# A two-graph attention kernel: the second graph's sort and lists placed in the first edge loop, and the first normalization in two parts

## The chip, the cores and the metric

The kernel runs on one core of a Trainium2 chip. A core has five engines with queues of their own: PE (TensorE, matrix products and transposes into PSUM), DVE (VectorE), ACT (ScalarE), POOL (GpSimd, here mostly the issuer of indirect gathers) and SP (SyncE, here the issuer of all other transfers). They meet only through semaphores. The metric is the device time of one execution in microseconds (us), the median of several.

## The reference, cut to what matters

`x` has 6250 rows of 256 channels. Two layers follow one another, each added to `x`, and each works on a normalized copy of it. The first is a graph attention over 100000 edges that come sorted by destination; the second is a graph attention over 131072 edges in random order, whose result only picks two of four experts for each row.

```python
x = x + _L0_gnn_ref(_layernorm(x), stack([src, dst]), W, a_left, a_right)
x = x + _L0_ffn_ref(_layernorm(x)[None], W_gat, ..., edge_index)[0]

# first layer: 8 heads of 32 channels, a loop edge for every node added
Wh = (x @ W.T).reshape(N, H, C)
e = leaky_relu(e_left[src] + e_right[dst], 0.2)
e_exp = exp(e - segment_max(e, dst)[dst])
alpha = e_exp / (segment_sum(e_exp, dst)[dst] + 1e-16)
out = segment_sum(Wh[src] * alpha, dst)

# second layer: the same attention with 4 heads of 4 channels, then
scores = _layernorm(agg, ln_gamma, ln_beta).reshape(M, 4, 4).mean(1)
topk_s, topk_i = top_k(scores, 2)
out = sum over e of g[e] * (gelu(x @ W1[e] + b1[e]) @ W2[e] + b2[e])
```

## The kernel before

**Units.** Nodes are cut into 50 tiles of 125 rows. The edges, in order of destination, are cut into slots of 256 edges; a slot that crosses the border of a tile is taken once for each tile, so that a slot always adds into one tile. Eight slots are a group. The first graph (`GNN`) has 55 groups in 4 blocks of 128 slots, the second (`FFN`) 71 groups in 5 blocks. For each slot the kernel keeps a list: the source and destination number of each edge (`IDX`), the destination's place in the tile (`DL`), and the slot's tile (`TROW`).

**Setup, up to the first edge loop.** SP loads the second graph's edges, all of `x` (into `X`, 50 tiles by 256 columns, with 20 transfers) and weights, and writes zeros into two tables. DVE makes `x`'s row statistics and, after the last tile, one set of scales (`layer_scales`). ACT and PE then go through the 50 tiles: normalize, transpose, project; `stage_out` puts each into one of four buffers, from which SP writes `g_table`, the table that the edges gather from. The first tiles stand in a hardware loop (`Fori`), the later ones are written out.

Beside this, DVE sorts the second graph's 131072 keys, 1024 on each of 128 partitions, by a bitonic network of 17 levels. Level n has n steps, 153 in all, and a step is a min and a max over the keys. Levels 11 to 17 also compare across partitions: for these PE transposes the keys in four 128x128 blocks for each half (`sort_switch`), ACT copies them back, and the reverse. There are 14 such switches. The keys lie in `KA` and `KB`, in the space `LOOP` that the edge loop later uses. Then `rows_below` and the lines after it count the slots of every tile for both graphs, POOL fetches 128 rows of sources and of destinations for each of the nine blocks, DVE unpacks each block (L1329 to L1344), PE turns it and ACT copies it into `IDX`, `DL` and `TROW`, SP stores two of its forms in memory. When all nine are done DVE raises `lists_ready`, on which the first loop waits.

**The first edge loop** (`loop(GNN)`). Five programs run a group apart. In each group POOL issues 16 gathers (L665, one of sources and one of destinations for each slot, into one of two buffers); before slot s it waits until PE has used slot s of the group two back. ACT packs the gathered logits (`EC`, L800), PE adds them up (L980), ACT copies the result (`XS`, L804), and DVE makes the softmax weights (`softmax`, from L1396 on: scale, two scans, subtract). ACT takes the exponent, PE transposes the weights (L993). Then eight slots follow: DVE selects (L1362), weighs (L1373) and adds PE's sum of two slots back (L1386); PE multiplies (L1010, 272 columns) and builds the next group's node terms (L970); ACT moves a tail of each sum (L774) and feeds the node terms (L766). Slots 6 and 7 of a group come after the next group's softmax. The sums go round four PSUM banks (`op_bank`). The loop is a `Fori` with two groups in its body, three groups ahead of it and two behind.

**After it.** The ends of runs are merged, node weights are made, and DVE adds the layer's result to `X` in ten chunks, with the statistics of the second normalization in three parts. Then come 50 more tiles, the second edge loop with the experts' products in it, a second merge, and the weighing of the outputs.

## Time and profile before

| what | us |
|---|---|
| time, median of 3 runs | 3418.77 (3417.49 to 3421.46) |
| time of the profiled execution | 3424.01 |
| its span in the trace | 3421.9 |
| setup, up to the first gather of the first loop | 383.7 |
| first loop, first gather to the last gather's end | 1131.5 (383.7 to 1515.2) |
| up to the first gather of the second loop | 1761.6 |
| last gather of the second loop begins | 3228.6 |

The trace shows one execution. Its span is 2.1 us shorter than that execution's device time, which lies 5.2 us above the median. A busy row of an engine says how long its instructions ran; what stands in square brackets behind a row of the timeline is how long the engine had been idle, and what ended that. The granted clock (PEclk) is a share of TensorE's full 2.4 GHz, so that 0.50 is 1.2 GHz.

### The profile page before, as it was taken

Reading aid. Unit: us, or ns where it says so; the run is one execution under the profiler, and the core shown is the slowest. Engines: PE = TensorE matmul, PEld = TensorE weight load, DVE = VectorE, ACT = ScalarE, POOL = GpSimd, SP = SyncE. Lnnn points to the kernel's source line nnn. Section 1 sums busy time; section 2 is a strip of 40 time slices with the busy share of each in tenths; the row PEclk is TensorE's granted clock in tenths of the full one; section 3 lists DMA queues with packets and bytes.
Section 4 is the critical chain, followed back from the end, with each engine's and each line's share of the span. In section 5 each row is a group of like instructions: output and inputs, shape, how many; then the busy total and the mean of one; then the engine's idle time right before and its main releaser. Section 6 shows DMA issues by size and latency. Waiting matters only on the chain.

```text
span 3421.9 us, 57102 instructions
## 1 busy us (share of the span) xinstructions
PE 2362.1 (69%) x10441; PEld 1616.6 (47%) x10441; DVE 1976.8 (58%) x5031; ACT 1177.7 (34%) x3626; POOL 2011.5 (59%) x2064
## 2 busy tenths in 40 slices
PE   2752377777777777771546888888888889888820
PEld 1431244444444444441435666666666666666520
DVE  8687466666666666666913444444444444444459
ACT  1431133333333333330323444444444444444410
POOL 1000577777777777750037777777777777777500
PEclk9565588888888889885557999999999999999955
DMA  7102444444444444433342222222222222222259
GB/s 199 36 22 48 122 136 132 131 134 132 133 136 133 134 131 133 131 99 78 90 78 43 55 58 54 53 53 54 53 58 57 55 53 53 53 53 54 46 118 267
DMA packets 251424, 312.79 MB, mean 91 GB/s; under 512 B 105388, under 2 KB 196912, under 8 KB 251178
## 3 DMA queue, kind: packets, MB, share of 16 engines
q1 hardware_dynamic: 171402, 177.20, 19.1%
q0 software_dynamic: 79808, 133.69, 18.0%
q14 instruction: 196, 1.61, 0.1%
q8 instruction: 18, 0.29, 0.0%
HBM read 255.31 MB, written 54.14 MB: 90 GB/s over the span
## 4 chain that ended last, share of the span: by engine, by line
POOL 32%; PE 25%; issue 14%; DVE 12%; DMA 3%; ACT 2%; ACTq 1%; DVEq 1%; SPq 1%; POOLq 0%
POOL LOOP L665 32%; PE BANK L1010 16%; PE BANK L970 5%; DVE X L1623 2%; PE BANK L980 1%; DVE FW L1400 1%; DVE RM L1402 1%; PE BANK L935 1%; PE BANK L1029 1%; DVE LOOP L1543 1%; DVE XLR L1396 1%; ACTq L765 1%; ACT XS L804 1%; DVE LOOP L1373 1%; DMA LOOP<-g_table,IDXB 1%
## 5 line engine op out<-in xcount | busy, mean ns | idle before, releaser
L665 POOL DMA_INDIRECT LOOP<-f_table,IDXB x1136 | 1122.0, 988 | 351.2 <-issue 344.1
L665 POOL DMA_INDIRECT LOOP<-g_table,IDXB x880 | 847.9, 964 | 300.2 <-issue 265.6
L1010 PE MATMUL BANK<-LOOP 128*128 128x96 f32 (+1 forms) x4032 | 946.3, 367 | 70.2 <-DVE LOOP L1386 48.3
L1010 PEld LDWEIGHTS BANK<-LOOP 128*128 128x128 f32 x4032 | 665.0, 207 | 277.4 <-issue 144.2
L1396 DVE SCALAR_TENSOR_TENSOR XLR<-XS 32x256 f32<-32x256 f32 (+1 forms) x126 | 52.7, 418 | 743.2 <-ACT XS L804 743.2
L774 ACT ACTIVATE LOOP<-BANK 32x24 f32<-32x24 f32 (+1 forms) x1008 | 268.6, 272 | 543.5 <-PE BANK L1010 531.6
L1019 PE MATMUL BANK<-BODY,LOOP 128*128 (+1 forms) x1088 | 397.5, 486 | 0.0
L766 ACT ACTIVATE LOOP<-ERS 125x12 bf16 (+1 forms) x1008 | 218.2, 217 | 407.8 <-issue 383.2
L1386 DVE TENSOR_TENSOR LOOP<-LOOP,BANK 125x24 f32 x568 | 100.8, 177 | 407.4 <-ACT LOOP L774 340.3
L1373 DVE TENSOR_TENSOR LOOP<-LOOP,BANK 128x512 f32<-128x512 f32 x440 | 297.4, 676 | 0.2 <-ACT LOOP L817 0.2
L980 PE MATMUL BANK<-IDF,EC 128*32 128x128 f32 (+1 forms) x504 | 90.7, 309 | 232.1 <-ACT EC L800 232.1
L1029 PE MATMUL BANK<-LOOP,IDX 128*125 128x256 f32 x816 | 247.9, 432 | 0.0
L970 PE MATMUL BANK<-LOOP 125*64 125x256 bf16 x1320 | 218.3, 283 | 41.5 <-ACT LOOP L766 32.0
L1362 DVE TENSOR_TENSOR LOOP<-ROW,DLB 128x256 f32<-128x256 f32 x568 | 238.9, 421 | 2.4 <-issue 0.2
L1029 PE MATMUL BANK<-LOOP,DL 128*125 128x256 f32 x816 | 231.7, 410 | 0.0
L1386 DVE TENSOR_TENSOR BODY<-BODY,BANK 125x272 f32 x440 | 190.7, 433 | 62.3 <-ACT LOOP L774 55.3
L1019 PEld LDWEIGHTS BANK<-BODY,LOOP 128*128 128x128 f32 x1088 | 185.2, 190 | 70.0 <-issue 0.6
L993 PE MATMUL BANK<-IDF,WL 64*128 64x64 f32 (+1 forms) x252 | 55.3, 307 | 213.5 <-DVE WL L1406 203.3
L970 PEld LDWEIGHTS BANK<-LOOP 125*64 125x64 bf16 x1320 | 115.1, 110 | 179.4 <-issue 92.6
L980 PEld LDWEIGHTS BANK<-IDF,EC 128*32 128x32 f32 (+1 forms) x504 | 52.3, 130 | 291.8 <-ACT EC L800 290.4
L1029 PEld LDWEIGHTS BANK<-LOOP,IDX 128*125 128x125 f32 x816 | 167.9, 213 | 43.7 <-issue 17.0
L649 POOL DMA_INDIRECT LOOP<-g_src_rows,CIDX x4 | 4.0, 990 | 312.1 <-DVEq L1318 305.3
(265 smaller groups left out, 3009.3 us busy)
## 6 DMA issues: line engine op xcount, KB each, us to landing
LOOP<-local_rows SPq DMA_DIRECT2D x126, 512.0 KB
y_rows<-ELR SPq DMA_DIRECT2D x68, 375.0 KB
LOOP<-f_table,IDXB POOLq DMA_INDIRECT x1136
BODY<-y_rows SPq DMA_DIRECT2D x18, 896.0 KB
LOOP<-g_table,IDXB POOLq DMA_INDIRECT x880
g_table<-LOOP SPq DMA_DIRECT2D x50, 128.9 KB
LOOP<-y_rows SPq DMA_DIRECT2D x7, 896.0 KB
cont_table<-BODY SPq DMA_DIRECT2D x10, 595.0 KB
```

The lines of the kernel that those rows point to most:

```text
L665: pool.indirect_dma_start(out=R[gat][:, a.r, k, s, 0:gat.W0], out_offset=None, in_=table[gat], in_offset=bass.IndirectOffsetOnAxis(ap=IDXB ...
L766: act.activation(TBS[gat][0:NT, a.q, s, :, gat.H * s:gat.H * (s + 1)], ERS[0:NT, bass.ds(t, 1), :, 0:gat.H].squeeze(1), ACT.Copy).then_inc ...
L774: act.activation(EV[gat][96:P, s, :], BANK[96:P, op_bank(gat, s), o:o + gat.W], ACT.Copy).then_inc(sums_out, 1)
L970: last = pe.matmul(BANK[0:gat.HS, a.q % LTN, 0:SLOT], TBS[gat][0:NT, a.q, s, c, :], ST[gat][0:NT, a.st, s * SLOT:(s + 1) * SLOT], start=(s ...
L980: last = pe.matmul(BANK[0:gat.HS, a.q % LTN, k * P:(k + 1) * P], EC[:, k, 0:gat.HS], IDF[:, :], start=False, stop=True, skip_group_check=True)
L1010: last = pe.matmul(BANK[:, op_bank(gat, s), 0:n], S[:, s % 4, k, :], rows, start=(k == 0), stop=(k == 1))
L1019: last = pe.matmul(BANK[:, 4 + f % 2, 0:UT * NT].rearrange("p (j n) -> p j n", n=NT), W1S[:, u.e, k, f * P:(f + 1) * P], XTA[:, bass.ds(u. ...
L1029: last = pe.matmul(BANK[0:NT, 6 + j // 2, j % 2 * D:(j % 2 + 1) * D], HH[f][:, j * NT:(j + 1) * NT], W2S[:, u.e, f, :], start=(f == 0), st ...
L1362: dve.tensor_tensor(S[:, s % 4, :, :], row.unsqueeze(1).to_broadcast([P, 2, P]), DLB[:, a.q, s, :].unsqueeze(2).to_broadcast([P, 2, P]), A ...
L1373: dve.tensor_tensor(rows, rows, w, ALU.mult).then_inc(messages, 1)
L1386: dve.tensor_tensor(acc, acc, BANK[0:NT, op_bank(gat, s), o:o + gat.W], ALU.add).then_inc(sums_added, 1)
L1396: dve.scalar_tensor_tensor(XLR[0:n, :], XS[0:n, :], SLOPE, XS[0:n, :], ALU.mult, ALU.max).then_inc(lrelu_done, 1)
```

## The change

**Order of the setup.** SP loads the first layer's weights first, then `x`, then the second graph's edges. The first graph's slots are counted and its rows named right after that (`name_rows(0, GNN)`), ahead of `x`'s statistics. The first scales are made in two parts (`X_PARTS`, tiles 0 to 9 and 10 to 49). PE and ACT go through the tiles without sort switches among them; the lists of the first graph's 4 blocks are turned and copied after tiles 28, 32, 36 and 40, out of PSUM banks 0 to 3. POOL clears `BODY` (13600 columns, where it was 10240, and DVE 3360 at the end) after the zeros are written and `b1` has been turned.

**The sort.** Levels 1 to 7 (28 steps) stay in the setup, after the first graph's lists. One more step reads `KA` and writes into `X` (`KAX`, `KBX`), once all tiles are projected. The other 124 steps stand in the first loop, 1 to 4 for each of groups 0 to 45, just ahead of that group's softmax on DVE (`SORT_STEPS`; 3 steps in 27 groups, 4 in groups 32, 37 and 43). The 14 switches stand in 14 of these groups: PE transposes one half after the group's second sum and the other after its fifth, ACT copies each behind its third and sixth, all through one bank (4), and DVE's next step waits for both copies. All steps now take whole rows of keys (`full_step`, two instructions of 128x512), where the steps from level 10 on took halves.

**The second graph's lists.** Group 46 unpacks the sorted keys and counts rows, SP writes them out, group 47 names the rows, and groups 49 to 53 each do one block: two more gathers at the start of POOL's group, DVE's unpacking ahead of the softmax, five transposes on PE, five copies on ACT, two stores on SP.

**The loop itself** is written out for all 55 groups. The sums go round three banks (5 to 7). After it SP loads tiles 0 to 34 of `x` again into `X` (`KEPT`), with 14 transfers, and DVE waits for them before the first chunk.

```diff
+    sizes = [[3] * 8 + [2]]
+    for level in range(ROW_BITS + 1, ALL_BITS + 1):
+        k = level - ROW_BITS
+        sizes.append([[1], [2], [3], [2, 2], [3, 2], [3, 3], [3, 2, 2]][k - 1])
+        sizes.append([3, 3, 2, 2] if k < 5 else [4, 3, 3])
...
+SORT_STEPS, SWITCHES, SORT_END = plan_sort()
+FIRST_BLOCK = SORT_END + 3
+BLOCK_AT = {FIRST_BLOCK + b: b for b in range(FFN.NB)}
...
-                with eng.Fori(1, (gat.NG - 3) // 2) as i:
-                    step(i, 1, False, False)
-                    step(i, 2, False, False)
-                for o in (gat.NG - 2, gat.NG - 1):
+                for o in range(3, gat.NG):
...
-            return 4 + s % 4 if gat is GNN else 2 + s % 2
+            return 5 + (a.g + s) % 3 if gat is GNN else 2 + s % 2
...
+                with sp.Fori(0, FIRST_LISTS // 4 + 1) as i:
+                    for r in range(4):
+                        table_rows(i, r)
+                for b in range(GNN.NB):
+                    store_lists(GNN, b)
+                    for r in range(4):
+                        table_rows(FIRST_LISTS // 4 + 1 + b, r)
...
+                sp.wait_ge(list_turned, GNN.NB + 2 * FFN.NB)
+                for t in range(0, KEPT, XL):
+                    in_two(sp, X[0:NT, t:t + XL, :], x_tiles[:, t:t + XL, :], x_reloaded)
...
+            for b in range(GNN.NB):
+                fetch_rows(GNN, b)
             pool.memset(TBS[GNN][:, :, :, :, :], 0.0).then_inc(blocks_cleared, 1)
+            pool.wait_ge(zeros_written, 16 * 42)
+            pool.wait_ge(weights_turned, 2)
+            pool.memset(BODY[:, :], 0.0).then_inc(body_cleared, 1)
...
+            for b in range(GNN.NB):
+                four(FIRST_LISTS // 4 + b, 4, True)
+                copy_lists(b)
...
+                        if gat is GNN and n in (1, 4):
+                            if o in SWITCHES:
+                                sort_switch(SWITCHES[o], n // 4)
...
+            for b in range(GNN.NB):
+                unpack_lists(GNN, b)
+            sort_to(1, LOOP_LEVEL)
+
             dve.wait_ge(staged, TILES)
             split_terms(ELR[0:NT, :, GH:2 * GH], GH)
+            sort_step(steps_before(LOOP_LEVEL))
...
+                    if gat is GNN:
+                        for done in SORT_STEPS.get(o, ()):
+                            sort_step(done)
+                        if o == SORT_END:
+                            unpack_sorted()
+                            rows_below(1, ADJF, FLF[:, :], P, EPP // SLOT)
+                        if o == SORT_END + 1:
+                            name_rows(1, FFN)
+                            set_edges(FFN)
+                        if o in BLOCK_AT:
+                            unpack_lists(FFN, BLOCK_AT[o])
                     softmax(gat, a)
```

On DVE at the border of two groups in the first loop, before: the sum of the old group's slot 3 is added to `BODY`, and the softmax of the next group follows at once.

```order
L1386 TENSOR_TENSOR BODY<-BODY,BANK 125x272
L1396 SCALAR_TENSOR_TENSOR XLR<-XS 64x256
L1400 SCALAR_TENSOR_TENSOR FW<-PENB,XLR 64x256
L1402 SCALAR_TENSOR_TENSOR RM<-PENB,FW 64x256
L1404 TENSOR_TENSOR FW<-XLR,RM 64x256
```

The same place after the change, ahead of a group with three steps: six instructions on the keys in `X` stand between the add (L1483) and the softmax (L1493).

```order
L1483 TENSOR_TENSOR BODY<-BODY,BANK 125x272
L1290 TENSOR_TENSOR X<-X 128x512
L1291 TENSOR_TENSOR X<-X 128x512
L1290 TENSOR_TENSOR X<-X 128x2x256
L1291 TENSOR_TENSOR X<-X 128x2x256
L1290 TENSOR_TENSOR X<-X 128x4x128
L1291 TENSOR_TENSOR X<-X 128x4x128
L1493 SCALAR_TENSOR_TENSOR XLR<-XS 64x256
```

Nothing else moved on DVE there; the softmax comes six instructions later in its queue.

On PE in one group of the first loop, before, from the logits (L980) on: weights back (L993), sums of slots 6 and 7 of the old group (L1010 x4), then node terms (L970) and sums in turn.

```order
L980 MATMUL BANK<-IDF,EC 64x128 x2
L993 MATMUL BANK<-IDF,WL 128x128 x2
L1010 MATMUL BANK<-LOOP 128x272 x4
L970 MATMUL BANK<-LOOP 64x256 x3
L1010 MATMUL BANK<-LOOP 128x272 x2
L970 MATMUL BANK<-LOOP 64x256 x3
L1010 MATMUL BANK<-LOOP 128x272 x2
L970 MATMUL BANK<-LOOP 64x256 x6
L1010 MATMUL BANK<-LOOP 128x272 x2
```

After it, in a group with a switch (L1083, L1096, L1113 and L1073 are the four lines above): two times four transposes of keys (L1033).

```order
L1083 MATMUL BANK<-IDF,EC 64x128 x2
L1096 MATMUL BANK<-IDF,WL 128x128 x2
L1113 MATMUL BANK<-LOOP 128x272 x4
L1033 MATMUL BANK<-IDF,X 128x128 x4
L1073 MATMUL BANK<-LOOP 64x256 x3
L1113 MATMUL BANK<-LOOP 128x272 x2
L1073 MATMUL BANK<-LOOP 64x256 x3
L1113 MATMUL BANK<-LOOP 128x272 x2
L1073 MATMUL BANK<-LOOP 64x256 x6
L1113 MATMUL BANK<-LOOP 128x272 x2
L1033 MATMUL BANK<-IDF,X 128x128 x4
```

The transposes stand between sums in 14 of the 55 groups, and nowhere in the setup any more.

## Rows read from the trace of the kernel before

**Rows 1.** Stages: start:end, length, busy (instructions) by engine, PEclk, DMA share, GB/s.

```profile
76.90:137.00 60.10, 48.48 (x112) 30.47 (x113) 41.04 (x66) 23.73 (x76) 0.00 (x0) 0.50 0.15 47
...
383.70:1540.00 1156.30, 837.96 (x3410) 514.42 (x3410) 771.91 (x1650) 355.23 (x1153) 847.92 (x880) 0.85 0.47 131
```

**Rows 2.** Timeline of DVE, one sort step: start, length, line, operation.

```profile
57.82 0.69 DVE L1204 TENSOR_TENSOR LOOP<-LOOP 128x512 f32<-128x512 f32 x1 [0.25 <-DVE NMR L1147]
58.43 0.69 DVE L1205 TENSOR_TENSOR LOOP<-LOOP 128x512 f32<-128x512 f32 x1
59.25 0.69 DVE L1204 TENSOR_TENSOR LOOP<-LOOP 128x512 f32<-128x512 f32 x1
```

**Rows 3.** Timeline of PE and ACT: projections of the setup's tiles.

```profile
64.64 1.18 PE L933 MATMUL BANK<-LOOP 128*125 128x272 f32 x4 [0.69 <-ACT LOOP L712]
...
68.74 1.18 PE L933 MATMUL BANK<-LOOP 128*125 128x272 f32 x4 [0.69 <-ACT LOOP L712]
...
93.67 2.17 PE L933 MATMUL BANK<-LOOP 128*125 128x272 f32 x4 [0.59 <-ACT LOOP L712]
...
106.47 2.17 PE L933 MATMUL BANK<-LOOP 128*125 128x272 f32 x4 [0.59 <-ACT LOOP L712]
```

**Rows 4.** Timeline of ACT: the fifth tile (tile 4) is staged.

```profile
76.87 0.18 ACT L718 ACTIVATE ELR<-BANK 125x16 f32 x1 [7.77 <-DMA g_table<-LOOP]
```

**Rows 5.** Timeline, end of the setup: first node-term split, last memset, first gather.

```profile
374.67 0.37 DVE L1154 CAST ERS<-ELR 125x400 bf16<-125x400 f32 x1
...
377.83 2.86 DVE L1350 MEMSET BODY<- 128x3360 f32 x1 [0.77 <-DVE ERS L1158]
...
383.73 0.94 POOL L665 DMA_INDIRECT LOOP<-g_table,IDXB  x1 [16.66 <-issue]
```

**Rows 6.** Timeline of DVE: two blocks of lists in a row begin.

```profile
323.91 0.15 DVE L1329 TENSOR_SCALAR C<-TCOL 128x1 f32<-128x1 f32 x1 [4.75 <-DMA LOOP<-g_dst_rows,CIDX]
...
328.50 0.15 DVE L1329 TENSOR_SCALAR C<-TCOL 128x1 f32<-128x1 f32 x1
```

**Rows 7.** ACT, 324 to 384, by form: instructions, busy, mean ns | idle before.

```profile
L758 ACT ACTIVATE IDX<-BANK 128x128 int32<-128x128 f32 x14 | 4.0, 289 | 65.0 <-PE BANK L1109 65.0
```

**Rows 8.** Waits of DVE, 430 to 1520: total us, times, longest.

```profile
DVE XLR L1396 <- ACT XS L804: 279.3, 53, 7.9
```

**Rows 9.** Groups of instructions, 384 to 1540: busy, mean ns | idle before.

```profile
L665 POOL DMA_INDIRECT LOOP<-g_table,IDXB x880 | 847.9, 964 | 300.2 <-issue 265.6 <-PE BANK L1010 34.6
```

**Rows 10.** Timeline of DVE: the softmax of two groups in a row begins.

```profile
966.24 0.42 DVE L1396 SCALAR_TENSOR_TENSOR XLR<-XS 64x256 f32<-64x256 f32 x1 [5.18 <-ACT XS L804]
...
986.77 0.42 DVE L1396 SCALAR_TENSOR_TENSOR XLR<-XS 64x256 f32<-64x256 f32 x1 [5.11 <-ACT XS L804]
```

**Rows 11.** Timeline: gathers of POOL beside the two scans of DVE.

```profile
987.28 0.68 DVE L1400 TENSOR_TENSOR_SCAN FW<-PENB,XLR 64x256 f32<-64x256 bf16 x1
987.42 1.30 POOL L665 DMA_INDIRECT LOOP<-g_table,IDXB  x1 [0.30 <-issue]
988.00 0.68 DVE L1402 TENSOR_TENSOR_SCAN RM<-PENB,FW 64x256 f32<-64x256 bf16 x1
```

**Rows 12.** Timeline of PE: four transposes at the low clock, four products at the high.

```profile
179.17 1.12 PE L956 MATMUL BANK<-IDF,LOOP 128*128 128x128 f32 x4 [6.11 <-DVE LOOP L1191]
...
985.68 0.65 PE L980 MATMUL BANK<-IDF,EC 128*64 128x128 f32 x4 [0.81 <-ACT EC L800]
```

**Rows 13.** Timeline of ACT: the packing of two groups in a row, the first late.

```profile
840.09 0.31 ACT L800 ACTIVATE EC<-LOOP 128x128 f32<-128x128 f32 x1 [1.66 <-DMA LOOP<-g_table,IDXB]
...
861.68 0.31 ACT L800 ACTIVATE EC<-LOOP 128x128 f32<-128x128 f32 x1
```

**Rows 14.** Timeline of SP's queue: the first transfers after the first loop.

```profile
1541.22 0.42 SPq L583 DMA_DIRECT2D LOOP<-cont_rows  x1
1575.45 3.15 SPq L374 DMA_DIRECT2D LOOP<-cont_table  x2
```

**Rows 15.** Timeline of SP's queue: the twenty transfers that load `X`.

```profile
2.80 21.86 SPq L374 DMA_DIRECT2D X<-in_x  x20
```

More of the change, by code:

```diff
@@ L437, in units_of @@
                     Unit(i, n - 1) if n >= 1 else None)
-        def steps_before(level):
-            return sum(range(1, level))
         def half_of(k, h):
@@ L569, in step @@
                             store_outputs(units_of(gat, i, o)[1])
+                        if gat is GNN and o == SORT_END:
+                            sp.wait_ge(f_sorted, 1)
+                            for k, rows in enumerate((f_src_rows, f_dst_rows)):
+                                sp.dma_start(rows[0:F_EDGES // SLOT, :].rearrange("(p r) e -> p (r e)", p=P), KBX[k].bitcast(i32)).then_inc(f_rows_ready, 16)
+                        if gat is GNN and o in BLOCK_AT:
+                            store_lists(FFN, BLOCK_AT[o])
                         if not is_last:
@@ new lines, in copy_lists @@
+            def copy_lists(n):
+                act.wait_ge(list_turned, n + 1)
+                g0 = n * P
+                w = min(P, GNN.SLOTS - g0)
+                for k in range(2):
+                    act.activation(IDX[:, g0:g0 + w, k], BANK[:, n % 2, k * P:k * P + w], ACT.Copy)
+                    act.activation(DL[:, g0:g0 + w, k], BANK[:, n % 2, (2 + k) * P:(2 + k) * P + w], ACT.Copy)
+                act.activation(TROW[0:1, g0:g0 + w], BANK[0:1, 2 + n % 2, 0:w], ACT.Copy).then_inc(list_copied, 1)
@@ new lines, in copy_f_lists @@
+            def copy_f_lists(b, half):
+                g0 = FFN.G0 + b * P
+                w = min(P, FFN.SLOTS - b * P)
+                act.wait_ge(list_turned, GNN.NB + 2 * b + half + 1)
+                if half == 0:
+                    act.activation(TROW[0:1, g0:g0 + w], BANK[0:1, 4, 2 * P:2 * P + w], ACT.Copy)
+                    act.activation(IDX[:, g0:g0 + w, 0], BANK[:, 4, 0:w], ACT.Copy)
+                    act.activation(IDX[:, g0:g0 + w, 1], BANK[:, 4, P:P + w], ACT.Copy).then_inc(list_copied, 1)
+                else:
+                    act.activation(DL[:, g0:g0 + w, 0], BANK[:, 4, 0:w], ACT.Copy)
+                    act.activation(DL[:, g0:g0 + w, 1], BANK[:, 4, P:P + w], ACT.Copy).then_inc(list_copied, 1)
@@ new lines, in turn_f_lists @@
+            def turn_f_lists(b, half):
+                n = GNN.NB + b
+                pe.wait_ge(list_unpacked, n + 1)
+                pe.wait_ge(list_copied, GNN.NB + 2 * b + half)
+                if half == 0:
+                    pe.transpose(BANK[0:1, 4, 2 * P:3 * P], TCOL[:, n:n + 1], IDF[:, :])
+                for k in range(2):
+                    last = pe.transpose(BANK[:, 4, k * P:(k + 1) * P], LF[FFN][:, n % 2, half, k * P:(k + 1) * P], IDF[:, :])
+                last.then_inc(list_turned, 1)
@@ L1009, in sums @@
                     n = gat.W if gat is GNN else 4 * gat.W
-                    last = pe.matmul(BANK[:, op_bank(gat, s), 0:n], S[:, s % 4, k, :], rows, start=(k == 0), stop=(k == 1))
+                    last = pe.matmul(BANK[:, op_bank(gat, a, s), 0:n], S[:, s % 4, k, :], rows, start=(k == 0), stop=(k == 1))
                 last.then_inc(slot_sums, 1)
@@ L1385, in add_sums @@
                 o = 0 if gat is GNN else s % 4 * gat.W
-                dve.tensor_tensor(acc, acc, BANK[0:NT, op_bank(gat, s), o:o + gat.W], ALU.add).then_inc(sums_added, 1)
+                dve.tensor_tensor(acc, acc, BANK[0:NT, op_bank(gat, a, s), o:o + gat.W], ALU.add).then_inc(sums_added, 1)
             def select_nodes(gat, a):
```

459 lines of the change are left out of this document (238 added, 221 removed).

## The prediction

> **What bounds the kernel now.** I read the views in this order: the stages, the chain of waits of the first loop, the timeline of one group, and the timeline of the setup. All sums are made against the profiled execution (3424.0 us, span 3421.9), which lies 5.2 us above the median of the runs; the last line is the median's.
>
> The setup lasts 383.7 us. After its first 77 us PE, ACT and the transfers all have room: in 76.9 to 137.0 the DMA engines are 15% busy [rows 1]. DVE sorts. A step is two instructions of 0.69 us, the second 0.61 us after the first, and the next step begins 1.43 us after the first one [rows 2]. 153 such steps are 219 us, and the nine blocks of lists come behind the sort, 4.6 us each (323.91 to 328.50) [rows 6]. So the setup is DVE's.
>
> The first loop is bound by two chains of nearly the same length. One is PE's and DVE's: a softmax begins every 20.53 us [rows 10]. The other is POOL's: 880 gathers, 847.9 us busy, and 300.2 us idle before them, of which 16.7 are ahead of the first [rows 5, 9]; that makes 1131.4 us, or 20.57 for each of 55 groups. A gather takes 0.96 and the gap behind it is 0.30 at the least [rows 9, 11], so 16 of them are 20.2 us, and POOL has only about 20 us of other waiting in the whole loop. DVE has a hole in each group: 279.3 us in 53 groups, 5.3 us each, all ahead of the softmax, while it waits for the logits [rows 8].
>
> **The change, part by part.**
>
> *Setup.* With 28 steps (40 us) on DVE, the 50 tiles set the end. Their start doesn't move: tile 4 is staged at 76.87, because the table's first rows leave SP's queue only behind the loads and the zeros [rows 4], and the change moves the same bytes ahead of them. From there the low clock's pace is (106.47 - 93.67)/4 = 3.20 us a tile [rows 3]; the granted clock of that stretch is 0.50, 1.2 GHz [rows 1]. 45 more tiles end at 76.9 + 144 = 221. Four list blocks come in between: five transposes (four are 1.12 [rows 12], so 1.4) and then five copies (0.29 each [rows 7], 1.4), with no tile copied meanwhile: 4 x 2.8 = 11, so 232. Then the split of the node terms (374.67 to 377.06, 2.4), one sort step (1.4), and from there to the first gather as now (380.69 to 383.73, 3.0) [rows 5]: the loop starts at 239. The memset of 2.9 us leaves that path. DVE can't be later: its third block waits for the first to be turned, after tile 28 (about 157), the fourth for the second, after tile 32 (about 172); add 4.6 and 40 and it is free at 217. POOL's larger memset falls at about 144, where DVE waits anyway. **Minus 145.** Bounds: if the lists' bursts lift the clock for the last 26 tiles, these go at (68.74 - 64.64)/2 = 2.05 [rows 3], 30 less, of which DVE's 217 lets 15 to 25 through; the other way, a block could cost a whole tile more, plus 13.
>
> *Sort steps in the loop, on DVE.* 27 groups have three steps, 4.3 us, and 16 have fewer: they fit in the hole of 5.3 [rows 2, 8]. Three have four, 5.7: plus 0.4 each. A block of lists is 4.6 [rows 6] and fits too; groups 46 and 47, whose few operations I take at the same, as well. The cover is thin: it is gone as soon as the steps start a microsecond late. DVE's part: 1 to 2 us.
>
> *Switches, on PE and ACT.* The transposes stand in PE's queue between sums, and the sums are the chain. Four take 1.12 at the low clock; at the high one the nearest row is four products of the same 128 columns in 0.65 [rows 12]. The first four come right after the idle stretch, the other four later: 1.12 + 0.65 = 1.8, times 14 = 25 us (ends: 18 and 31). The blocks add 5 x 5 transposes, 5 us. ACT's copies stand behind a sum's tail and ahead of the next node terms; I take 4 us in all (0 to 14). Three banks in place of four cost nothing: the add that PE must now wait for stands in DVE's queue ahead of the weighing that PE waits for already. PE's chain: 2 + 25 + 5 + 4 = 36.
>
> *POOL.* Ten more fetches are 10 x 1.25 = 12.5 us. And the gathers get a neighbour. Where one begins under a scan, which reads two tiles of SBUF, it lasts longer: it begins at 987.42, the scan ends at 987.96, 0.54 later, and it takes 1.30 instead of 0.95 [rows 11]. So it is held until about 0.18 before the scan's end, and then goes, though the next scan starts 0.04 later. The sort's min and max also read two tiles of SBUF and last as long. A gather that is let go at 0.51 in a step starts its successor 1.25 later, 0.33 into the next step, which is held again until 0.51: gathers and steps fall in step, 1.43 instead of 1.25 each. 124 steps x 0.18 = 22 us. POOL's chain: 12.5 + 22 + 1 = 36. Ends: 13 and, with the whole 0.51 each time, 76.
> The Trainium skill (SBUF — State Buffer, "Who interferes with whom") says the same of DVE instructions with two SBUF inputs against a GpSimd instruction that reads SBUF, but adds, as inferred, that tensor_tensor doesn't stall descriptor generation, which needs the write side. By that the 22 us would be nothing and POOL's chain 13; the row above is of a scan, so it speaks against it only by likeness.
>
> *Both chains together.* Each grows by 36. They overlap where both are long at once; POOL's extra is spread over 46 groups, PE's sits in 22. I take 36 plus a quarter of the other, **plus 45**; ends 25 (no port cost) and 72 (nothing overlaps).
>
> *The loop written out.* SP, POOL, DVE, ACT and PE lose a jump in every second group. Each engine has idle time elsewhere in its group except the two chains, and what is left of POOL's and PE's is at most the 20 us of waiting above. I take 0, between minus 5 and plus 3.
> The Trainium skill (Runtime: NRT & Kernel Launch, "Instruction fetch mechanics") says that a taken branch can force a fetch before execution goes on, and straight code streams; by it the loop would gain up to those 5 us. No row here shows a stall at the jump.
>
> *After the loop.* SP issues 14 loads behind that of the run ends (1541.22) and has nothing to do until 1575.45 [rows 14]. Twenty such loads took 21.9 us to issue [rows 15], so 14 take 15. Cover: 34 us of merging. 0, and 5 if the data land late. The second loop and all behind it are unchanged.
>
> Sum: 3424 - 145 + 45 = 3324, less 5 for the median: **3319**.
>
> **The rivals.**
>
> *A. The clock takes its share.* Once the packing was 1.66 us late, for its gathers, and the next came 21.59 us after it, where 20.5 is usual: the wait cost 1.1 us again [rows 13]. If POOL keeps PE waiting like that in most of 46 groups, it is up to 50 us more: 3340 to 3370. For it: POOL's chain becomes the longer one in non-switch groups. Against: the wait there would be half a microsecond, not 1.6.
>
> *B. The tiles run at the high clock.* The setup ends 20 to 25 us earlier: about 3296. For it: PE gets bursts of transposes among tiles that it lacks in 76.9 to 137.0 [rows 1]. Against: in that stretch PE is 81% busy and stays at 0.50.
>
> *C. Slower: the gathers are shut out.* If the port passes from one instruction of the sort to the next without a gap, a gather waits for the whole run of steps. POOL then loses all 124 x 1.43 = 177 us: 3419 - 145 + 177 + 13 = 3464. It decides from where a step costs POOL more than (145 - 13)/124 = 1.06 us. For it: the second instruction begins before the first ends (0.61 against 0.69) [rows 2]. Against: the gather at 987.42 was let in between two scans that stand 0.04 apart [rows 11].
>
> *D. It does less than it says.* DVE's steps start late, since they wait for ACT's last copies, and the hole no longer covers them: 1.5 us in each of 46 groups, 70 us instead of 45: 3345. Its range lies within A's.
>
> **How the numbers follow.** Forecast, 3300 to 3340: 0.50. A and D, 3340 to 3385: 0.25. B, 3275 to 3300: 0.15. Over 3385 but faster: 0.04. C, slower: 0.05, and 0.01 within 0.2% (which is about what can be told from no change). The range 3280 to 3380 leaves out about 0.16. Faster 0.94, same 0.01, slower 0.05.
>
> **What would show it.** The first gather of the loop at 239 (227 to 252). PE's pace among tiles 3.2 us at a granted clock of 0.50. Gathers that begin under the sort at 1.1 to 1.3 us, their starts 1.43 apart; a mean over the loop of 0.99 instead of 0.964. Groups of 21.3 us on average, those with a switch at about 22, the five with blocks at 22.8, POOL's 16 gathers and two fetches. DVE's wait for the logits down from 5.3 to about 1 us in groups with three steps. The loop, first gather to last, at 1177. The prediction is wrong if the tiles start before 77, if DVE and not PE ends the setup, or if the packing waits for its gathers by more than a microsecond in most groups.

## The result and the profile after

| what | before, us | after, us |
|---|---|---|
| median | 3418.13 (3416.91 to 3421.46) | 3280.07 (3275.35 to 3283.12) |
| profiled execution, span | 3424.0, 3421.9 | 3279.8, 3278.0 |
| setup, up to the first gather | 383.7 | 209.8 |
| first loop, first gather to last one's end | 1131.5 | 1164.7 |
| from there to the second loop's first gather | 246.4 | 246.4 |
| second loop, up to the start of its last gather | 1466.9 | 1463.4 |
| the rest | 193.4 | 193.7 |

The ratio is 0.9594, with a 95% interval of 0.9581 to 0.9608: 138 us less, where 100 were forecast. The stages say where. The setup gave 173.9 (forecast 145), the first loop took 33.2 (forecast 45), the second loop gave 3.5 (forecast 0), and what lies behind the first loop didn't move. The forecast also took 5 off for the profiled execution of before, which lay that far above its median; the one of after lies on its median.

**The setup.** PE's timeline of the changed kernel, at both ends of the stretch in which the tiles are written out (tile 24 is the row at 139.64, tile 40 the one at 177.05):

```profile
136.46 2.17 PE L1009 MATMUL BANK<-LOOP 128*125 128x272 f32 x4 [0.51 <-ACT LOOP L769]
...
139.64 2.18 PE L1009 MATMUL BANK<-LOOP 128*125 128x272 f32 x4 [0.18 <-ACT LOOP L769]
...
142.66 1.71 PE L1009 MATMUL BANK<-LOOP 128*125 128x272 f32 x4 [0.42 <-ACT LOOP L769]
...
145.20 1.18 PE L1009 MATMUL BANK<-LOOP 128*125 128x272 f32 x4 [0.62 <-ACT LOOP L769]
...
147.22 1.18 PE L1009 MATMUL BANK<-LOOP 128*125 128x272 f32 x4 [0.62 <-ACT LOOP L769]
148.24 0.27 PE L1048 MATMUL BANK<-IDF,LOOP 128*128 128x128 f32 x1
...
177.05 1.18 PE L1009 MATMUL BANK<-LOOP 128*125 128x272 f32 x4 [0.81 <-ACT LOOP L769]
...
187.99 2.07 PE L1009 MATMUL BANK<-LOOP 128*125 128x272 f32 x4 [0.79 <-ACT LOOP L769]
...
191.07 2.17 PE L1009 MATMUL BANK<-LOOP 128*125 128x272 f32 x4 [0.59 <-ACT LOOP L769]
```

Two rows 3.2 us apart are two tiles at the low clock, as in [rows 3]. With tile 25, the second one written out (the first expectation below miscounts it as 24), the projections begin to fall from 2.18 to 1.18, and the tiles come every 2.02. That is 5.6 us ahead of the first turned lists (L1048 at 148.24). 11 us into the second hardware loop (the row at 187.99) they slow down, and from 191.07 on they take 2.17 again. The view of stages, columns as in [rows 1], gives the granted clock of these stretches and of the first loop:

```profile
76.90:142.66 65.76, 50.98 (x122) 31.54 (x122) 12.90 (x42) 26.23 (x86) 10.29 (x6) 0.53 0.18 55
142.66:187.99 45.33, 30.64 (x141) 21.49 (x141) 32.03 (x68) 27.90 (x101) 7.74 (x1) 0.99 0.45 111
187.99:203.00 15.01, 12.02 (x26) 7.04 (x26) 13.22 (x21) 4.84 (x17) 0.00 (x0) 0.50 0.15 44
209.80:1374.50 1164.70, 854.35 (x3483) 528.35 (x3483) 939.33 (x1978) 366.77 (x1211) 880.46 (x890) 0.84 0.49 134
```

The end of the setup, where DVE's last step of level 7 and PE's last tile come in together, and the first gather:

```profile
201.86 0.69 DVE L1291 TENSOR_TENSOR LOOP<-LOOP 128x512 f32<-128x512 f32 x1
203.01 0.37 DVE L1254 CAST ERS<-ELR 125x400 bf16<-125x400 f32 x1 [0.46 <-ACT LOOP L776]
...
209.80 0.95 POOL L725 DMA_INDIRECT LOOP<-g_table,IDXB  x1 [59.40 <-issue]
```

**The first loop.** POOL's groups of instructions from 209 to 1376 (as [rows 9]), and DVE's wait for the logits from 260 to 1360 (as [rows 8]):

```profile
L725 POOL DMA_INDIRECT LOOP<-g_table,IDXB x880 | 870.6, 989 | 340.6 <-issue 310.1 <-PE BANK L1113 29.2 <-DMA IDXB<-IDX 1.2
L697 POOL DMA_INDIRECT X<-f_src_rows,CIDX x5 | 5.0, 1000 | 1.5 <-issue 1.2 <-PE BANK L1113 0.3
L697 POOL DMA_INDIRECT X<-f_dst_rows,CIDX x5 | 4.9, 976 | 1.5 <-issue 0.9 <-PE BANK L1113 0.6
```

```profile
DVE XLR L1493 <- ACT XS L872: 86.3, 48, 5.0
```

Of POOL's idle time 59.4 us lie ahead of its first gather. What is left, 281.2, is the usual 0.30 behind each gather, six gaps of about 2.4 us and one of 0.9: POOL waits for nobody. Its gathers are 22.7 us longer than before (870.6 against 847.9), and the ten fetches with their gaps are 12.9. DVE's wait has fallen from 5.3 us a group to 1.8, and ahead of groups 3 to 45 to between 0.5 and 1.1 in 23 of the 24 with three steps.

How a gather meets the sort, DVE and POOL together in one group with two steps (L1290 is the min, L1291 the max):

```profile
735.64 0.69 DVE L1290 TENSOR_TENSOR X<-X 128x512 f32<-128x512 f32 x1 [0.29 <-ACT X L805]
735.78 1.37 POOL L725 DMA_INDIRECT LOOP<-g_table,IDXB  x1 [0.30 <-issue]
736.25 0.69 DVE L1291 TENSOR_TENSOR X<-X 128x512 f32<-128x512 f32 x1
737.07 0.69 DVE L1290 TENSOR_TENSOR X<-X 128x512 f32<-128x512 f32 x1
737.46 1.12 POOL L725 DMA_INDIRECT LOOP<-g_table,IDXB  x1 [0.31 <-issue]
737.68 0.68 DVE L1291 TENSOR_TENSOR X<-X 128x512 f32<-128x512 f32 x1
738.88 0.95 POOL L725 DMA_INDIRECT LOOP<-g_table,IDXB  x1 [0.30 <-issue]
```

The first gather begins 0.55 before the min's end and takes 0.42 longer than 0.95. In the whole loop some 125 gathers begin under a min or a max of the sort (L1290, L1291, L1301, L1302); they are 22.6 us longer than 125 times 0.945. 316 begin under a select (L1459) or a weighing (L1470), which read one tile from SBUF and one from PSUM: 0.95 each, nothing added.

**After the loop.** SP's queue, the reload of `X` and the next transfer behind it (as [rows 14]):

```profile
1401.07 14.71 SPq L416 DMA_DIRECT2D X<-in_x  x14
1435.19 3.24 SPq L416 DMA_DIRECT2D LOOP<-cont_table  x2
```

### The profile page after: what moved, and what is told of

It is laid out like the page before. It is cut to its first block, busy times and chain, and to the rows that moved or that the text cites. A ratio compares the mean times of both kernels' runs of the same rounds, so it can differ in the third digit from the quotient of the medians.

```text
span 3278.0 us, 52930 instructions
## 1 busy us (share of the span) xinstructions
PE 2353.3 (72%) x10441; PEld 1613.0 (49%) x10441; DVE 1945.0 (59%) x4868; ACT 1176.9 (36%) x3627; POOL 2033.8 (62%) x2064
## 4 chain that ended last, share of the span: by engine, by line
POOL 33%; issue 12%; DVE 8%; PE 8%; DMA 3%; ACT 1%; SPq 0%; POOLq 0%; DVEq 0%; ACTq 0%
POOL LOOP L725 33%; PE BANK L1113 4%; DVE X L1734 2%; PE BANK L1011 1%; PE BANK L1073 1%; DVE LOOP L1653 1%; PE BANK L1132 1%; DMA LOOP<-g_table,IDXB 1%; PE BANK L1190 1%; DMA LOOP<-y_rows 0%; DMA LOOP<-f_table,IDXB 0%; DVE STAT L1660 0%; DVE BODY L1653 0%; PE BANK L1083 0%; DMA LOOP<-cont_table 0%
## 5 line engine op out<-in xcount | busy, mean ns | idle before, releaser
L725 POOL DMA_INDIRECT LOOP<-g_table,IDXB x880 | 870.6, 989 | 340.6 <-issue 310.1
L1113 PE MATMUL BANK<-LOOP 128*128 128x96 f32 (+1 forms) x4032 | 955.0, 370 | 72.7 <-DVE LOOP L1483 42.1
L1113 PEld LDWEIGHTS BANK<-LOOP 128*128 128x128 f32 x4032 | 667.0, 208 | 283.9 <-issue 130.0
L1493 DVE SCALAR_TENSOR_TENSOR XLR<-XS 32x256 f32<-32x256 f32 (+1 forms) x126 | 52.6, 417 | 545.1 <-ACT XS L872 545.1
L1483 DVE TENSOR_TENSOR LOOP<-LOOP,BANK 125x24 f32 x568 | 100.9, 178 | 404.1 <-ACT LOOP L842 331.1
L1470 DVE TENSOR_TENSOR LOOP<-LOOP,BANK 128x512 f32<-128x512 f32 x440 | 297.8, 677 | 0.2 <-ACT LOOP L885 0.2
L1083 PE MATMUL BANK<-IDF,EC 128*32 128x128 f32 (+1 forms) x504 | 93.7, 317 | 233.6 <-ACT EC L868 233.6
L1073 PE MATMUL BANK<-LOOP 125*64 125x256 bf16 x1320 | 223.9, 288 | 37.6 <-ACT LOOP L834 28.2
L1483 DVE TENSOR_TENSOR BODY<-BODY,BANK 125x272 f32 x440 | 191.1, 434 | 88.1 <-ACT LOOP L842 83.2
L1459 DVE TENSOR_TENSOR LOOP<-ROW,DLB 128x256 f32<-128x256 f32 x568 | 239.1, 421 | 5.7 <-PE BANK L1113 3.6
L1073 PEld LDWEIGHTS BANK<-LOOP 125*64 125x64 bf16 x1320 | 117.5, 112 | 171.3 <-issue 104.3
L1096 PE MATMUL BANK<-IDF,WL 64*128 64x64 f32 (+1 forms) x252 | 57.6, 318 | 200.8 <-DVE WL L1503 187.2
L1083 PEld LDWEIGHTS BANK<-IDF,EC 128*32 128x32 f32 (+1 forms) x504 | 53.6, 133 | 293.9 <-ACT EC L868 292.2
L1459 DVE TENSOR_TENSOR LOOP<-BANK,DLB 128x256 f32<-128x256 f32 x440 | 183.7, 417 | 1.7
```

The costliest lines, as they stand in the source:

```text
L725: pool.indirect_dma_start(out=R[gat][:, a.r, k, s, 0:gat.W0], out_offset=None, in_=table[gat], in_offset=bass.IndirectOffsetOnAxis(ap=IDXB ...
L1073: last = pe.matmul(BANK[0:gat.HS, a.q % LTN, 0:SLOT], TBS[gat][0:NT, a.q, s, c, :], ST[gat][0:NT, a.st, s * SLOT:(s + 1) * SLOT], start=(s ...
L1083: last = pe.matmul(BANK[0:gat.HS, a.q % LTN, k * P:(k + 1) * P], EC[:, k, 0:gat.HS], IDF[:, :], start=False, stop=True, skip_group_check=True)
L1113: last = pe.matmul(BANK[:, op_bank(gat, a, s), 0:n], S[:, s % 4, k, :], rows, start=(k == 0), stop=(k == 1))
L1459: dve.tensor_tensor(S[:, s % 4, :, :], row.unsqueeze(1).to_broadcast([P, 2, P]), DLB[:, a.q, s, :].unsqueeze(2).to_broadcast([P, 2, P]), A ...
L1470: dve.tensor_tensor(rows, rows, w, ALU.mult).then_inc(messages, 1)
```

## The experiments

Stages are of each one's profiled execution; ratios are against the kernel before on the same chip, with their 95% intervals.

| kernel | first gather | first loop | second loop | median | ratio |
|---|---|---|---|---|---|
| r0_before | 381.2 | 1130.6 | 1468.2 | 3417.1 | 1.0002 (0.9993 to 1.0012) |
| b1_unrolled | 379.4 | 1135.7 | 1457.1 | 3412.3 | 0.9977 (0.9968 to 0.9986) |
| r0_after | 215.3 | 1166.0 | 1459.7 | 3277.0 | 0.9594 (0.9581 to 0.9606) |
| s1_straight | 189.7 | 1166.0 | 1461.1 | 3256.8 | 0.9521 (0.9498 to 0.9544) |
| s2_early | 205.6 | 1171.7 | 1462.1 | 3270.1 | 0.9542 (0.9502 to 0.9582) |
| s3_both | 186.7 | 1166.9 | 1459.3 | 3259.9 | 0.9524 (0.9493 to 0.9555) |
| u1_one_part | 199.3 | 1165.6 | 1456.8 | 3269.5 | 0.9555 (0.9528 to 0.9582) |
| l1_turns_twice | 208.7 | 1179.8 | 1460.6 | 3291.7 | 0.9622 (0.9604 to 0.9640) |
| l2_quarters | 212.5 | 1158.5 | 1458.6 | 3276.3 | 0.9585 (0.9571 to 0.9598) |
| v1_nine_levels | 184.5 | 1164.6 | 1458.0 | 3254.1 | 0.9513 (0.9500 to 0.9527) |
| v2_quarters | 190.8 | 1154.1 | 1457.8 | 3238.9 | 0.9463 (0.9448 to 0.9479) |
| v3_one_part | 184.1 | 1149.7 | 1461.3 | 3237.4 | 0.9476 (0.9462 to 0.9491) |

### What lifts the clock of the tiles

**s1_straight**: every loop over tiles in the setup is written out, six edits of this kind on PE, ACT and SP.

```diff
-            with pe.Fori(1, FIRST_LISTS // 2) as i:
+            for i in range(1, FIRST_LISTS // 2):
```

> The setup's 50 tiles are written out on SP, ACT and PE; the lists are still turned after tiles 28, 32, 36 and 40, the loop is untouched. In the changed kernel the clock rose at 142.66, with tile 24, where PE's hardware loop ends and ahead of the first turned lists (148.24), and fell again at 187.99, some tiles into the second hardware loop. Theory (straight code keeps PE's gaps short and so its clock up): tiles 4 to 27 also run at 2.0 us in place of 3.2, the first lists are turned at about 127, the last tile is staged at about 175, and DVE, which sorts for 40 us from 142 on, ends the setup: first gather at about 190, total 3260. Rival (it is the turned lists' bursts that lift the clock and hold it): tiles 4 to 27 stay at 3.0 and a granted clock of 0.50, the high clock lasts from 142 to about 190, first gather at 205, total 3275. Rival (neither, the clock's rise is a chance of phase): anything between, and a clock that rises elsewhere.

The first gather came at 189.7 and the median is 3256.8, as the theory had it (190 and 3260). The view of stages, from 84 to 128, with no list turned in it:

```profile
84.00:128.00 44.00, 30.22 (x133) 20.47 (x132) 12.89 (x42) 26.29 (x88) 14.76 (x6) 1.00 0.25 75
```

Tiles 7 to 27 ran at the high clock and 2.02 us apiece, with no burst of transposes near them. The rival that credits the turned lists is out. The edit writes out the loops of SP, ACT and PE together; no run tells which of them matters.

**s2_early**: the hardware loops stay, the written-out stretch is moved to tiles 12 to 27.

```diff
-FIRST_LISTS = 24
+FIRST_LISTS = 12
```

> The first hardware loop of the setup is shorter (FIRST_LISTS 12 in place of 24): the lists are turned after tiles 16, 20, 24 and 28, at written-out tiles 12 to 27, and the second hardware loop runs from tile 28 to 47. Theory (straight code): the high clock moves along with the written-out tiles, from about 105 to 140, tiles 28 to 49 run at 3.2, and as many tiles as before get the high clock: the last tile is staged at about 203 as now, DVE has sorted by about 165, and the first gather comes at 209, total 3280. Rival (DVE's sort is what ends the setup, and PE's tiles just happen to end with it): the first gather comes with the tiles' end earlier, below 195. Rival (the turned lists lift the clock and it then stays): high from 115 to the end, first gather at about 185, total 3255.

The high clock moved along: projections of 1.18 from 105.84 on. But it outlived the written-out stretch: the loop's tiles 28 to 35 kept it too, 2.1 to 2.2 us apart, and only at 155.21 did it fall. Stages:

```profile
107.00:153.00 46.00, 30.40 (x144) 21.19 (x142) 39.81 (x68) 28.80 (x104) 11.74 (x2) 1.00 0.47 112
153.00:199.00 46.00, 36.83 (x87) 22.65 (x88) 13.40 (x22) 17.30 (x57) 0.00 (x0) 0.53 0.14 43
```

The four times lie 31 us apart (3251.4 to 3282.2), with mean granted clocks of 0.840 and 0.841 in the two short executions and 0.831 in the two long ones; 22 tiles times 1.1 us are 24. This fits tiles of the hardware loop that keep the high clock in one execution and lose it in another, though only one of the four has a trace. The theory's figure of 3280 is one end of what this kernel does.

Traces of the same setup code say it directly. The changed kernel lost the high clock at 187.99, r0_after at 180.86, and in l1_turns_twice, whose setup is unchanged, the tiles of the second hardware loop kept it to the last one, projected at 195.88. There the tiles were 4.4 us earlier than in the changed kernel and the first gather only 1.1, for DVE's last step of level 7 ended at 202.0: with faster tiles DVE ends the setup.

**s3_both**: both edits.

> Both edits: all 50 tiles written out and the lists turned after tiles 16, 20, 24 and 28. Theory (straight code lifts the clock, DVE waits for the turned lists): tiles at 2.0 us from 79 on, the last one staged at about 172, DVE has sorted by 157, so PE ends the setup: first gather at 179, total 3250. Rival (the high clock needs the turned lists' bursts): low clock to about 110 and again from about 150: first gather at about 205, total 3275.

The median is 3259.9, and the first gather came at 186.7 in place of 179: written out or not, tiles 5 to 10 stayed at 2.17 in this execution, and the projections sped up only with the one at 97.71. The edit pays, but no more than s1_straight.

**u1_one_part**: one part of the change undone.

```diff
-X_PARTS = [0, 10, 50]
+X_PARTS = [0, 50]
...
-            rstd(1, X_PARTS[1], X_PARTS[2])
-            act.wait_ge(scales_ready, 2)
```

> The changed kernel with the first scales made in one part, as before: one part of the change undone. Theory (tile 4 waits for SP's writes of the table, which end at 77 either way, and DVE waits for the turned lists until 149 in any case): no change, 3278 to 3282; a gap of 1.9 us on PE at 88.6, where ACT turned to the second part, goes, and DVE's first two lists come at 45 in place of 92. Rival (the first part lets the first four tiles and with them the pipeline start earlier): up to 5 us slower.

Neither came: the median is 3269.5, with times from 3252.4 to 3277.7. In the profiled execution the tiles of the first hardware loop had the high clock from 88.00 to 114.55 and lost it again; the tiles came to their end 10 us earlier. In the changed kernel tile 7 was faster too (1.57 at 84.91), but tile 8 followed only 3.73 us later, behind ACT's turn to the second part, at 1.70, and tile 9 was back at 2.18. Without that pause tile 8 followed after 2.45 us, at 1.18. One profile doesn't show that the pause decides it. Two parts of scales buy nothing here.

### What bounds the first loop

**l1_turns_twice**: each switch's transposes are done twice.

```diff
+                for _ in range(2):
-                for c in range(4):
+                    for c in range(4):
```

> Each switch of the sort in the first loop transposes its keys twice on PE into the same place (8 transposes for 4 in each half), in 14 groups: 0.6 to 1.1 us more on PE for each half, 17 to 30 us in all. Theory (the first loop of the changed kernel is POOL's: 880 gathers and 10 fetches without a wait, its end set by them alone): the loop, first gather to last, stays at 1164.7 within 3 us, total 3280 to 3283. Rival (PE's queue is the chain that the switches lengthen, as the prediction had it): 17 to 30 us more, total 3297 to 3310.

Against the changed kernel's profile the loop grew by 15.1 us, a little less than the rival's 17. At the high clock eight transposes took 1.04 where four took 0.60, at the low one 1.91 where four took 1.06; over all 28 halves it is 33.3 in place of 19.0, so PE was given 14.4 us. POOL, 208 to 1389:

```profile
L725 POOL DMA_INDIRECT LOOP<-g_table,IDXB x880 | 873.0, 992 | 352.9 <-issue 305.3 <-PE BANK L1114 40.7 <-DMA IDXB<-IDX 7.0
```

Without the 59.1 ahead of the first gather POOL is idle for 293.8 us, 12.6 more than in the changed kernel: it now waits ahead of slots 0 and 6, mostly in groups with a switch. The theory that POOL alone sets the loop falls: PE's chain is about as long. How much of the 14.4 us shows is less sure than one profile makes it look. The kernels that leave this loop as it is took 1164.7 to 1171.7; three of them (s1_straight, s2_early, s3_both) ran on the chip of this one, and against these it is 8 to 14 us longer. In the total the intervals of 0.9622 and 0.9594 still touch.

**l2_quarters**: a step of the sort is four instructions of 128x256 in place of two of 128x512.

```diff
-                dve.tensor_tensor(klo, lo, hi, ALU.min).then_inc(half_sorted[0], 2)
-                dve.tensor_tensor(khi, lo, hi, ALU.max).then_inc(half_sorted[1], 2)
...
+                for op, kept_, sem_ in ((ALU.min, klo, half_sorted[0]), (ALU.max, khi, half_sorted[1])):
+                    for k in range(2):
+                        dve.tensor_tensor(cut(kept_, k), cut(lo, k), cut(hi, k), op).then_inc(sem_, 1)
```

> Each full step of the sort is four instructions of 128x256 in place of two of 128x512; the rest is the changed kernel. Theory (a gather that begins under a min or max is held until about 0.18 before its end, so a shorter instruction holds it for less): the 116 gathers that began under a step cost 20.7 us in all; with instructions of 0.42 begun about 0.36 apart the longest hold falls from 0.51 to 0.24, the mean over the loop from 0.991 to about 0.979, and POOL's busy time by about 10 us. If POOL's chain alone sets the loop it falls from 1164.7 to 1155; if PE's is as long, as the doubled turns say (loop plus 15), it falls by 0 to 3 only: total 3277 to 3280. Rival (the gathers are kept out whenever DVE reads two tiles, whatever the length of one instruction): the mean stays at 0.991 or rises, and the total by as much as 10 us, since four instructions keep DVE longer.

```profile
L725 POOL DMA_INDIRECT LOOP<-g_table,IDXB x880 | 856.5, 973 | 351.2 <-issue 311.5 <-PE BANK L1113 35.3 <-DMA IDXB<-IDX 4.4
```

POOL's gathers (212 to 1372) are 14.1 us shorter: the 131 that begin under a quarter cost 7.4 us, where the 116 under a half cost 20.7. Of these 14.1 the loop got 6.2, since POOL's idle time grew by 7.8 (351.2 less 62.2 ahead of the first gather is 289.0). Most of the added idle time ends with PE (35.3 against 29.2 in the changed kernel), 3.2 with the transfers of the index lists. This is the other side of l1_turns_twice: relieve one chain and the other takes over. The loop's 1158.5 lies 6 us below the shortest of the unedited ones, a difference no larger than their own spread. In the total the two kernels can't be told apart (0.9585 and 0.9594, intervals overlap).

**b1_unrolled**: the kernel before, its first loop written out.

```diff
-                with eng.Fori(1, (gat.NG - 3) // 2) as i:
-                    step(i, 1, False, False)
-                    step(i, 2, False, False)
-                for o in (gat.NG - 2, gat.NG - 1):
+                for o in range(3, gat.NG):
```

> The kernel before, with its first edge loop written out for all 55 groups and nothing else changed: one part of the change alone. Theory (the prediction's term for it, 0, between minus 5 and plus 3: the jumps fall into waits): the loop stays at 1131.5, total 3418 to 3421. Rival (the jump cost PE or POOL something in each second group, 26 times, and this is where the changed loop won back the 9 us by which it came out shorter than the sum): loop about 1122, total 3409. Rival (code that is never run twice has to be brought in): 3 to 10 us slower.

**r0_before** and **r0_after**: both kernels unedited, for their stages.

> The kernel before, unedited, profiled beside the other runs, so that the stages of one chip can be set against each other. Its written-out twin came out 9 us (0.9977, interval 0.9968 to 0.9986) shorter, with a first loop of 1135.7, a setup of 379.4 and a second loop of 1457.1. Theory (the gain of writing out lies in the first loop): here the first loop is 9 us longer than there, about 1143. Rival (it lies outside the loop, in how setup and second loop happen to run on this chip): first loop at 1132 to 1136, second loop at about 1467, setup at about 384.

> The changed kernel, unedited, on the same chip as its variants. Theory (the tiles of the setup find the high clock with the written-out stretch, tile 24 on, and lose it in the hardware loop behind it): first gather between 205 and 213, first loop 1165 within 3, total 3275 to 3283. Rival (on this chip the hardware loop's tiles keep the high clock by chance, as they did in the variant with one part of the scales): first gather below 200, total below 3270.

Writing out is worth 0.23% of the kernel before, so b1_unrolled's total missed the theory's 3418 to 3421; but the rival that puts the gain into the first loop missed too. That loop is 5.1 us longer in the profile (2.3 of them are one gap of POOL's that took 4.7 in place of 2.4). In the two profiles, taken on different chips, the gain is in the second loop, whose code neither edit touches. POOL's gathers there, r0_before and then b1_unrolled:

```profile
L665 POOL DMA_INDIRECT LOOP<-f_table,IDXB x1136 | 1123.2, 989 | 351.1 <-issue 343.2 <-DMA IDXB<-IDX 5.2 <-PE BANK L1010 2.7
```

```profile
L662 POOL DMA_INDIRECT LOOP<-f_table,IDXB x1136 | 1112.1, 979 | 351.2 <-issue 342.3 <-DMA IDXB<-IDX 5.3 <-PE BANK L1007 3.7
```

The idle time is the same to 0.1 us; the gathers are 11.1 us shorter. Some 253 of them begin under DVE's select, which here reads two tiles of SBUF, in r0_before, and only 192 in b1_unrolled, and these cost 24.2 and 11.7 us. So in this pair the second loop's time goes with how the selects fall against the gathers. In two profiles with the first loop in hardware it is 1467 and 1468, in twelve with it written out 1457 to 1463. Why writing out shifts the one against the other is open; no run tests it.

r0_after gave the kernel's time again on another chip (3277.0). In it the tiles had the high clock from 144.45 on, lost it for a tile or two at 160.48 and 170.69 and for good at 180.86, and the first gather came at 215.3, a little later than its expectation had it.

### A version that beats both

**v1_nine_levels**: s3_both, with eight levels of the sort in the setup.

```diff
-LOOP_LEVEL = 8
+LOOP_LEVEL = 9
...
-    sizes = [[3] * 8 + [2]]
+    sizes = [[3] * 6]
...
-        sizes.append([3, 3, 2, 2] if k < 5 else [4, 3, 3])
+        sizes.append([3, 3, 2, 2])
```

> The setup with all tiles written out and lists turned after tiles 16 to 28, as measured at 3260, and now the eighth level of the sort too in the setup, with 8 steps fewer in the loop and no group of more than three steps. Theory (DVE has slack of about 20 us in that setup, 8 steps take 11.4 there; each step in the loop costs POOL 0.18 and the three groups of four steps cost 1.3 us each): first gather at 187 as in that kernel, loop 3 to 5 us shorter, total 3255. Rival (DVE is late in the setup, so the steps only change their place): total 3262 to 3266.

**v2_quarters**: the same with the quarters of l2_quarters. **v3_one_part**: that with u1_one_part's edit.

> The version with all tiles written out, eight levels of the sort in the setup and no group of four steps (3254), now with each step of the sort as four instructions of 128x256. Theory (shorter instructions hold the gathers for less: in the changed kernel the mean fell from 0.991 to 0.974 and the loop from 1164.7 to 1158.5, since PE's chain takes over): first loop 1158 in place of 1164.6, total 3246 to 3250. In the setup 36 steps take a little longer on DVE, and DVE ended its sort only 3 us after PE's last tile: up to 3 us of it may come back. Rival (both gains are the same microseconds, since PE's chain now sets the loop): 3252 to 3256.

> The version above with the first scales in one part again. Theory (ACT's turn to the second part left PE idle for 2 to 3 us at the ninth tile, and DVE's first lists waited for it until 92): first gather 1 to 3 us earlier, total 3244 to 3248. Rival (tile 4 waits for the table's writes in any case and the gap at the ninth tile only moves the phase): the same total as the version above.

v1_nine_levels came at 3254.1, near its 3255, but not in the way expected: the first gather was 2.5 us earlier than thought, and the loop, forecast 3 to 5 us shorter, stayed at 1164.6. v2_quarters is 3238.9, clearly below the changed kernel (0.9463 against 0.9594) and below its own forecast of 3246 to 3250: against r0_after on the same chip the setup gives 24.5 us and the first loop 11.9. Fewer steps alone gave the loop next to nothing and quarters alone about 6. That fits two chains that must both get shorter, but a profile each, with unedited loops 7 us apart, doesn't show it, nor which chain the fewer steps shortened. v3_one_part can't be told from v2_quarters, as its rival had it.

## Why the prediction was right or wrong, point by point

- **Bounds of before**: right. The setup was DVE's, and the loop had two chains of nearly one length; l1_turns_twice and l2_quarters show that the changed loop has them too.
- **Start of the tiles at 77**: right, tile 4 was staged at 78.02; the tiles of the first hardware loop then came every 3.2 us.
- **45 tiles at 3.20 (144 us)**: the step that failed, and the largest one. 20 of these tiles, 25 to 44, ran at the high clock: from 142.66 to 187.99 they took 45.3 us with the lists among them, where the sum had 20 x 3.20 + 11 = 75. That is all of the setup's 29 us. Some 22 of it are the tiles' pace. The rest is the list blocks, a term mis-sized in the same step: a tile with a block ahead of it came 2.75 to 2.98 us after the one before in place of 2.02, so the four blocks cost 3.6 us and not 11. In the first block PE's five transposes took 0.7 us from 148.24 on where the sum had 1.4, ACT's five copies 0.9 from 148.98 on where it had 1.4, and 0.95 of these 1.6 us was added to the tiles' time. Rival B had the outcome, but its reason, bursts of transposes, fell with s1_straight, and its 20 to 25 us were too few, for I held DVE's 217 to be a floor. The turned lists came earlier with the tiles, and DVE ended at 202.5; the 157 and 172 behind that floor also count about one tile too many (28 tiles are through at 76.9 + 23 x 3.20 = 150.5). I had taken one pace from a hardware loop and carried it over tiles that the change writes out. The trace of before showed what those do. PE's timeline there, the first four written-out tiles:

```profile
142.75 2.17 PE L933 MATMUL BANK<-LOOP 128*125 128x272 f32 x4 [0.61 <-ACT LOOP L712]
145.76 2.08 PE L933 MATMUL BANK<-LOOP 128*125 128x272 f32 x4 [0.42 <-ACT LOOP L712]
148.67 1.18 PE L933 MATMUL BANK<-LOOP 128*125 128x272 f32 x4 [0.62 <-ACT LOOP L712]
150.69 1.18 PE L933 MATMUL BANK<-LOOP 128*125 128x272 f32 x4 [0.62 <-ACT LOOP L712]
```

  The second of them already stands behind a gap of 0.42, where the hardware loop has 0.59 [rows 3], and the third runs at 1.18. Then PE waits for the sort and the next four begin at the low clock again, so the stretch's mean hid it. Four of the six stretches of four tiles reach 1.18 there; all have the sort's transposes ahead of them, so that trace alone couldn't rule out Rival B's reason.
- **The end of the setup**: split, step and index as forecast; from the last tile to the first gather 7 us. That PE and not DVE ends the setup held by less than half a microsecond (DVE's last step ended at 202.5, its split began at 203.0, behind ACT), and in l1_turns_twice it was DVE. The forecast had 15 us between them.
- **Sort steps in DVE's hole**: right. In groups of three about 0.5 to 1.1 us of waiting is left, in those of four none.
- **POOL's chain, plus 36**: right, 22.7 for the gathers and 12.9 for the fetches, against 22 and 12.5. Lock-step came out loosely: where two gathers in a row begin under the sort their starts are 1.25 to 1.76 apart, most often 1.43. A gather took 1.12 to 1.13 us on average under the sort's `tensor_tensor` and 0.95 under a select or weighing with one input in PSUM, and shorter instructions give 14 us back. The Trainium skill (SBUF — State Buffer, "Who interferes with whom") infers that `tensor_tensor` doesn't stall descriptor generation; by that the sort would have cost the gathers nothing, and here it cost 22.6 us. The same section says that a DVE instruction with two SBUF inputs contends with a GpSimd instruction that reads SBUF, and the trace agrees if a gather counts as one for the list `IDXB` that it reads; whether it is held for its list or for its descriptors no run here tells.
- **PE's chain, plus 36**: about right as a whole, since 14.4 us more on it lengthened the loop by 8 to 15 at once. The switches' transposes took 19.0 us where the sum had 25, as most of the first halves also ran at the high clock; the other parts were not measured one by one.
- **A quarter of the other chain on top (9 us)**: the second term that was mis-sized. It came out at nothing; the loop is POOL's own sum, 35.6 less 2.4 of other gaps, plus 33.2. l2_quarters shows the coupling at work only once the chains differ: 8 of 14 us were taken back.
- **The loop written out, 0**: right for the first loop and missed for the second, which the sum held to be unchanged: minus 3.5 in this pair, minus 8.5 between r0_before and r0_after. The Trainium skill's rule on taken branches (Runtime: NRT & Kernel Launch, "Instruction fetch mechanics") would have given the gain to the first loop; the trace doesn't agree, as that loop took 1135.7 in b1_unrolled and 1130.6 in r0_before.
- **After the first loop**: right, 246.4 both times. The 14 loads took 14.7 us to issue, within 34.
- **The 5 us for the median**: this offset belonged to one execution, and the profile of after had none. It hid 5 us of the other misses.
- **Rivals A, C and D** didn't come: POOL waits for nobody, and gathers got in between any two instructions of the sort.

Together: 3319 less 29 for the tiles and lists of the setup, less 12 for the first loop and less 3 for the second loop, plus 5 for the offset, is 3280.

## What to carry to other kernels

A pace read from a stretch holds for that code at that clock: before it is multiplied by many tiles, look for any rows of the same instruction at the other level, and at what stood ahead of them, even where the stretch's mean says low. Where two chains have one length, an edit to one of them can give back less than it takes off: here some 6 of 14 us, in one profile. And work put into one engine's hole is to be priced on its neighbours: here that neighbour is POOL, and shorter instructions cut the price of each gather under the sort from 0.18 to 0.06 us.

## What the runs showed of the hardware that was not expected

- In the same code the tiles have two speeds, 2.02 and 3.0 to 3.2 us, by the granted clock. In the profiles of the five kernels with all tiles written out the clock rose between 82 and 100 us and then stayed, but for dips of a tile or two in s1_straight; in hardware loops it came and went from one profile to the next, in the same code too. What in the written-out code lifts it these runs don't tell.
- POOL stands still for 2.2 to 2.7 us ahead of its 114th gather and of each 112th after that in the first loop, in before and after alike, and not once in the second loop. The seventh such gap, ahead of gather 786, is there in before and missing in after, where it falls among the fetches. In the changed kernel, the last gather ahead of such a gap and the next one:

```profile
501.97 0.95 POOL L725 DMA_INDIRECT LOOP<-g_table,IDXB  x1 [0.30 <-issue]
505.31 1.34 POOL L725 DMA_INDIRECT LOOP<-g_table,IDXB  x1 [2.39 <-issue]
```

  In some executions one to three of these gaps are longer, up to 4.7 us. The cause is open.
- The time of the second loop, which nobody edited, moved by 11.1 us (0.8%) between r0_before and b1_unrolled, and the busy time of its gathers moved by the same 11.1 us.
